# Output stage with four buffers of x and attention rows, 8 KB pieces and token tables turned by TensorE

## What was changed

Three parts of the output stage change, and the layout that feeds it. Attention and x rows get four buffers in place of two, loaded four chunks ahead, and `wo` is loaded once the raw weight buffers are free. `attnT` is laid out by chunk, and a partition takes four consecutive tokens of a chunk (token 4 p + t), so that x, attention rows and the output move in 8 KB contiguous pieces per partition; the stationary operand of the output matmul is read with a stride of four. Since the token order within a chunk is new, the tables `pos` and `wts` are turned at the start of `experts`: four transposes on TensorE, a copy by ScalarE, a store to HBM and four loads of 16-byte pieces, all issued by SyncE ahead of the second block's loads.

```diff
-    attn_d = dram("attnT", (NIT, P, T), f32)
+    attn_d = dram("attnT", (NCH, P, NG, CH), f32)
+    tok_d = dram("of_tokens", (4, NTOK), f32)
...
+
+        tok4 = sb("of_tokens", [P, 4, NCH, TPC], f32)
+        rows_f = sb("rows_of_tokens", [P, 2, NT], f32)
...
-                    sp.dma_start(attn_d[bass.ds(it, 1), :, n * CH:(n + 1) * CH].rearrange("o p t -> (o p) t"),
-                                 ot[:, n % 2, :]).then_inc(ot_out[n % 2], 16)
+                    sp.dma_start(attn_d[bass.ds((it // NG) * CPB + n, 1), :, bass.ds(it % NG, 1), :]
+                                 .rearrange("o p g t -> (o p) (g t)"), ot[:, n % 2, :]).then_inc(ot_out[n % 2], 16)
...
+    turned = sb("of_tokens_turned", [NT, 4, P], f32)
...
     def sync(sp):
+        sp.wait_ge(tok_cp, 1 + UP)
+        sp.dma_start(tok_d.rearrange("s (t q) -> t s q", q=P), turned[:, :, :]).then_inc(tok_out, 16)
+        sp.wait_ge(tok_out, 16 + UP)
+        for s in range(4):
+            sp.dma_start(tok4[:, s, :, :], tok_d[s:s + 1, :].rearrange("o (c p t) -> (o p) c t", p=P, t=TPC))\
+              .then_inc(tok_in, 16)
...
         stages.attention_products_over(dve)
+        nc.vector.tensor_copy(rows_f[:, :, :], pos[:, :, :]).then_inc(rows_cp, 1)
         for q in range(PARTS):
...
         stages.attention_outputs_stored(act)
+        act.wait_ge(tok_tr, 1 + UP)
+        nc.scalar.activation(turned[:, :, :].rearrange("t s q -> t (s q)"), yps[0][0:NT, :], ACT.Copy)\
+            .then_inc(tok_cp, 1)
...
         turn(0, 0, 1)
+        pe.wait_ge(rows_cp, 1 + UP)
+        for s in range(4):
+            src = rows_f[:, s, :] if s < 2 else wts[:, s - 2, :]
+            last = nc.tensor.transpose(yps[0][0:NT, s * P:(s + 1) * P], src, ident_sb[:, :])
+        last.then_inc(tok_tr, 1)
...
     def products_over(engine):
+        engine.wait_ge(tok_in, 4 * 16 + UP)
         engine.wait_ge(y_full, NRUN * RT + UP)
...
 
+    def raw_weights_free(sp):
+        sp.wait_ge(w_lo, NRUN * PARTS + UP)
+
     def rows_stored(engine):
+        engine.wait_ge(tok_in, 4 * 16 + UP)
         for n in range(2):
...
-def combine(nc, scope, ctx, keep, stages, x, woutT, attn_d, ys_d, pos, wts, out):
+def combine(nc, scope, ctx, keep, stages, x, woutT, attn_d, ys_d, tok4, out):
 
     f32, i32 = mybir.dt.float32, mybir.dt.int32
     ALU, ACT = mybir.AluOpType, mybir.ActivationFunctionType
+    BUF = 4
     sb, ps, sem = scope(ctx, "combine", stages.sems, keep)
 
     sem0 = scope(ctx, "combine_pool", keep=keep)[2]
-    gate = [sb(f"moe_gate{n}", [P, TPC, D], f32) for n in range(2)]
-    res = [sb(f"result{n}", [P, TPC, D], f32) for n in range(2)]
-    y1 = [sb(f"first_choice{n}", [P, TPC, D], f32) for n in range(2)]
-    y2 = [sb(f"second_choice{n}", [P, TPC, D], f32) for n in range(2)]
-    sb("skipped", [P, 3, KD, D], f32)
+    gate, res, y1, y2, at, xr = [None] * 2, [None] * 2, [None] * 2, [None] * 2, [None] * BUF, [None] * BUF
+
+    def attention_rows(n):
+        at[n] = sb(f"attn_chunk{n}", [P, NG, CH], f32)
+
+    def x_rows(n):
+        xr[n] = sb(f"x_chunk{n}", [P, TPC, D], f32)
+
 
     wo = sb("wo", [P, NG, D], f32)
-    at = [sb(f"attn_chunk{n}", [P, NG, CH], f32) for n in range(2)]
-    xr = [sb(f"x_chunk{n}", [P, TPC, D], f32) for n in range(2)]
+    attention_rows(2)
+    x_rows(2)
+    attention_rows(3)
+
+    for n in range(2):
+        gate[n], res[n] = sb(f"moe_gate{n}", [P, TPC, D], f32), sb(f"result{n}", [P, TPC, D], f32)
+    y1[0], y2[0] = sb("first_choice0", [P, TPC, D], f32), sb("second_choice0", [P, TPC, D], f32)
+    y1[1] = sb("first_choice1", [P, TPC, D], f32)
+
+    for n in range(2):
+        attention_rows(n)
+        x_rows(n)
+    x_rows(3)
+    y2[1] = sb("second_choice1", [P, TPC, D], f32)
     ix = [sb(f"row_index{n}", [P, 2, TPC], i32) for n in range(2)]
     wt = [sb(f"weights{n}", [P, 2, TPC], f32) for n in range(2)]
     sps = [[ps(f"s_psum{n}_{t}") for t in range(TPC)] for n in range(2)]
     w_in = sem("wo_in")
-    in_ = [sem(f"chunk_in{n}") for n in range(2)]
+    in_ = [sem(f"chunk_in{n}") for n in range(BUF)]
 
     passed = sem("passed")
     idx, got = sem("index_copied"), [sem0(f"gathered{n}") for n in range(2)]
@@ -1507,94 +1553,99 @@
     def free(i):
         return i * TPC + UP
 
+    def chunks(engine):
+
+        with nc.Fori(0, NCH // BUF, engines=bass.OrderedEngineSet([engine.engine]), hint_back_edge=True) as i:
+            for n in range(BUF):
+                yield BUF * i + n, n, i, n % 2, BUF // 2 * i + n // 2
+
+    def load(sp, c, n):
+        sp.dma_start(at[n][:, :, :], attn_d[bass.ds(c, 1), :, :, :].rearrange("o p g t -> (o p) g t"))\
+          .then_inc(in_[n], 16)
+        sp.dma_start(xr[n][:, :, :], x[bass.ds(c * CH, CH), :].rearrange("(p t) d -> p t d", p=P))\
+          .then_inc(in_[n], 16)
+
     def sync(sp):
+        stages.raw_weights_free(sp)
+        sp.dma_start(wo[:, :, :], woutT.rearrange("(k p) o -> p k o", p=P)).then_inc(w_in, 16)
         stages.second_weights_free(sp)
-        sp.dma_start(wo[:, :, :], woutT.rearrange("(k p) o -> p k o", p=P)).then_inc(w_in, 16)
-        with sp.Fori(0, NCH // 2) as i:
-            for n in range(2):
-                c = 2 * i + n
-
-                sp.wait_ge(s_full[n], free(i))
-                sp.wait_ge(add[n], free(i))
+        for n in range(BUF):
+            load(sp, n, n)
+        with nc.Fori(0, NCH // BUF - 1, engines=bass.OrderedEngineSet([sp.engine]), hint_back_edge=True) as i:
+            for n in range(BUF):
+
+                sp.wait_ge(s_full[n % 2], tiles(BUF // 2 * i + n // 2))
                 sp.sem_inc(moved_on, 1)
-                batch, at_t = c // CPB, (c % CPB) * CH
-                sp.dma_start(at[n][:, :, :], attn_d[bass.ds(batch * NG, NG), :, bass.ds(at_t, CH)]
-                             .rearrange("g p t -> p g t")).then_inc(in_[n], 16)
-                sp.dma_start(xr[n][:, :, :], x[bass.ds(c * CH, CH), :].rearrange("(t p) d -> p t d", p=P))\
-                  .then_inc(in_[n], 16)
+                sp.wait_ge(add[n % 2], tiles(BUF // 2 * i + n // 2))
+                sp.sem_inc(moved_on, 1)
+                load(sp, BUF * (i + 1) + n, n)
 
     def gpsimd(pool):
         stages.expert_rows_stored(pool)
-        with pool.Fori(0, NCH // 2) as i:
-            for n in range(2):
-                c = 2 * i + n
-
-                pool.wait_ge(mix[n], free(i))
-                nc.gpsimd.tensor_copy(ix[n][:, :, :], pos[:, :, bass.ds(c * TPC, TPC)]).then_inc(idx, 1)
-                pool.wait_ge(idx, c + 1 + UP)
-                pool.sem_inc(passed, 1)
-                for t in range(TPC):
-                    for m, y in ((0, y1), (1, y2)):
-                        nc.gpsimd.indirect_dma_start(y[n][:, t, :], None, ys_d[:, :],
-                                                     bass.IndirectOffsetOnAxis(ap=ix[n][:, m, t:t + 1], axis=0),
-                                                     bounds_check=NRUN * BLK - 1).then_inc(got[n], 16)
+        for c, n, i, m, u in chunks(pool):
+            pool.wait_ge(mix[m], free(u))
+            nc.gpsimd.tensor_copy(ix[m][:, :, :], tok4[:, 0:2, bass.ds(c, 1), :].rearrange("p s o t -> p s (o t)"))\
+                .then_inc(idx, 1)
+            pool.wait_ge(idx, c + 1 + UP)
+            pool.sem_inc(passed, 1)
+            for t in range(TPC):
+                for s, y in ((0, y1), (1, y2)):
+                    nc.gpsimd.indirect_dma_start(y[m][:, t, :], None, ys_d[:, :],
+                                                 bass.IndirectOffsetOnAxis(ap=ix[m][:, s, t:t + 1], axis=0),
+                                                 bounds_check=NRUN * BLK - 1).then_inc(got[m], 16)
 
     def vector(dve):
         stages.experts_products_over(dve)
-        with dve.Fori(0, NCH // 2) as i:
-            for n in range(2):
-                c = 2 * i + n
-                nc.vector.tensor_copy(wt[n][:, :, :], wts[:, :, bass.ds(c * TPC, TPC)]).then_inc(wt_cp, 1)
-                dve.wait_ge(wt_cp, c + 1 + UP)
-                dve.wait_ge(got[n], (i + 1) * 2 * TPC * 16)
-                for t in range(TPC):
-                    nc.vector.tensor_scalar(y1[n][:, t, :], y1[n][:, t, :], wt[n][:, 0, t:t + 1], None,
-                                            ALU.mult).then_inc(y_w, 1)
-                for t in range(TPC):
-                    dve.wait_ge(y_w, c * TPC + t + 1 + UP)
-
-                    nc.vector.scalar_tensor_tensor(out=gate[n][:, t, :], in0=y2[n][:, t, :],
-                                                   scalar=wt[n][:, 1, t:t + 1], in1=y1[n][:, t, :],
-                                                   op0=ALU.mult, op1=ALU.add).then_inc(mix[n], 1)
-                dve.wait_ge(in_[n], (i + 1) * 32 + UP)
-                dve.wait_ge(o_out[n], i * 16 + UP)
-                for t in range(TPC):
-                    dve.wait_ge(act_d[n], tiles(i, t))
-                    dve.wait_ge(s_full[n], tiles(i, t))
```

(81 more changed lines are left out.)

## The program it belongs to

```python
x = L0_attn_x
xn = _layernorm(x, axis=-1)
s = _L0_attn_ref(xn, L0_attn_W_qkv, L0_attn_W_out)      # causal attention, then o @ W_out.T
g = _silu(_L0_ffn_ref(xn, L0_ffn_router_w, L0_ffn_router_b, L0_ffn_we_gate, L0_ffn_we_up, L0_ffn_we_down))
x = x + s * g
return x
```

```python
# _L0_ffn_ref, cut
topk_weights, topk_indices = jax.lax.top_k(x_flat @ router_w + router_b, k=2)
topk_weights = jax.nn.softmax(topk_weights, axis=-1)
# rows sorted by expert; per expert: (silu(t @ we_gate) * (t @ we_up)) @ we_down
ff_out = ff_out * sorted_weights[:, None]
output_flat = jnp.zeros_like(x_flat).at[sorted_token_idx].add(ff_out)
```

## The kernel as it stood

| | |
|---|---|
| time, median of 3 runs | 4499.39 us (4499.35 to 4504.78) |
| time of the profiled execution | 4498.87 us |
| its span | 4497.2 us |
| granted TensorE clock, mean (1 is full speed) | 0.981 |
| PE busy (matmul) | 4328.0 us, 96% |
| PEld busy (weight load) | 2892.4 us, 64% |
| DVE busy | 2899.1 us, 64% |
| ACT busy | 2341.3 us, 52% |
| POOL busy | 2406.4 us, 54% |
| DMA moved | 702.40 MB, mean 156 GB/s |
| SyncE issues the second expert block's rows, first weights | 2945.65 us, 2947.34 us |
| first expert block's first matmul | 2952.66 us |
| first loads of the output stage issued | 4204.70 us |
| last matmul of the output stage ends | 4489.06 us |

### Its profile

How to read it: one execution, slowest core, us unless ns; L and a number is a source line. 1 busy time by engine, 2 the same in 40 slices (tenths; PEclk the granted TensorE clock), 3 DMA queues, 4 the chain that set the end, 5 groups by cost and what they waited for, 6 DMA issues and landing times. The chain is left out here.

```text
span 4497.2 us, 94966 instructions
## 1 busy us (share of the span) xinstructions
PE 4328.0 (96%) x27284; PEld 2892.4 (64%) x27284; DVE 2899.1 (64%) x5244; ACT 2341.3 (52%) x4728; POOL 2406.4 (54%) x2516
## 2 busy tenths in 40 slices
PE   7999994999999999999999999989999999999888
PEld 5777772555555555555555555479999999999633
DVE  4555556777776777776777776456666666666465
ACT  2222220555555555555555555566666666666311
POOL 2334332888887888887888887821111111111453
PEclk9999995999999999999999999999999999999999
DMA  4554556133432343432333432157777777777697
GB/s 175 191 188 171 183 183 141 58 98 95 102 88 59 94 98 95 102 87 58 96 98 95 102 85 59 67 194 234 234 238 234 235 234 234 238 233 236 217 345 273
DMA packets 361147, 702.40 MB, mean 156 GB/s; under 512 B 37312, under 2 KB 70208, under 8 KB 354496
## 3 DMA queue, kind: packets, MB, share of 16 engines
q1 hardware_dynamic: 288832, 522.40, 39.5%
q0 software_dynamic: 26880, 88.10, 6.1%
q10 hardware_dynamic: 45184, 88.61, 5.3%
HBM read 487.71 MB, written 210.24 MB: 155 GB/s over the span
## 5 line engine op out<-in xcount | busy, mean ns | idle before, releaser
L1051 DVE TENSOR_REDUCE attend_piece_max<-attend_s_psum 128x1 f32<-128x512 f32 (+3 forms) x2560 | 1432.8, 603 | 534.7 <-PE attend_s_psum L1137 520.4
L1109 ACT ACTIVATE attend_probsT<-attend_t_psum 128x512 f32<-128x512 f32 (+3 forms) x2560 | 1237.2, 536 | 967.2 <-PE attend_t_psum L1160 921.4
L1000 POOL TENSOR_TENSOR attend_prob_sums<-attend_probsT 128x512 f32<-128x512 f32 (+1 forms) x1024 | 1212.2, 1214 | 393.1 <-ACT attend_probsT L1109 392.2
L1137 PE MATMUL attend_s_psum<-attend_operands_k_rows,attend_operands_q_rows 96*128 96x512 f32 (+3 forms) x2560 | 1038.3, 409 | 1.2 <-DVE attend_piece_max L1051 1.2
L1160 PE MATMUL attend_t_psum<-attend_operands_q_rows,attend_operands_k_rows 98*128 98x512 f32 (+3 forms) x2560 | 1014.3, 407 | 4.5 <-ACT attend_probsT L1109 2.7
L1326 POOL TENSOR_TENSOR experts_hidden_part<-experts_hidden,experts_hidden_part 128x256 fp32r<-128x256 f32 x284 | 231.5, 815 | 1042.2 <-ACT experts_hidden_part L1378 1042.2
L1306 DVE TENSOR_TENSOR experts_weights_part<-experts_raw,experts_weights_part 128x512 fp32r<-128x512 f32 x852 | 612.6, 751 | 137.2 <-ACT experts_weights_part L1301 120.6
L1160 PEld LDWEIGHTS attend_t_psum<-attend_operands_q_rows,attend_operands_k_rows 98*128 98x128 f32 x2560 | 498.9, 196 | 180.3 <-ACT attend_probsT L1109 104.2
L1170 PE MATMUL attend_o_psum<-attend_probsT,attend_operands_v_blocks 128*32 128x512 f32 (+3 forms) x5120 | 602.5, 543 | 2.7 <-ACT attend_o_sum L1115 2.6
L1137 PEld LDWEIGHTS attend_s_psum<-attend_operands_k_rows,attend_operands_q_rows 96*128 96x128 f32 x2560 | 508.6, 199 | 127.2 <-DVE attend_piece_max L1051 70.2
L1301 ACT ACTIVATE experts_weights_part<-experts_raw 128x512 fp32r<-128x512 f32 x852 | 492.1, 618 | 0.0
(11 more groups left out here) (134 smaller groups left out, 4204.3 us busy)
## 6 DMA issues: line engine op xcount, KB each, us to landing
experts_raw<-in_wg SPq DMA_DIRECT2D x71, 1024.0 KB, 5.1
experts_raw<-in_wu SPq DMA_DIRECT2D x71, 1024.0 KB, 5.2
experts_raw<-in_wd SPq DMA_DIRECT2D x71, 1024.0 KB, 6.2
attend_operands_k_rows<-kT_parts SPq DMA_DIRECT2D x48, 1024.0 KB, 14.2
attend_operands_q_rows<-qT_parts SPq DMA_DIRECT2D x192, 256.0 KB, 5.1
experts_x_rows<-sorted_rows SPq DMA_DIRECT2D x71, 512.0 KB, 7.4
expert_rows<-experts_y_rows ACTq DMA_DIRECT2D x71, 512.0 KB, 7.7
qT_parts<-project_rotated_part SPq DMA_DIRECT2D x128, 256.0 KB
```

The costliest lines, as they stand in the source:

```text
L1000: nc.gpsimd.tensor_tensor(dst, first, pt[:, b % PR, 0:w], ALU.add).then_inc(added, 1)
L1051: nc.vector.tensor_reduce(mx[:, s, h, t, piece:piece + 1], s_ps[i % SU][:, 0:w], AX, ALU.max).then_inc(s_used, 1)
L1109: nc.scalar.activation(pt[:, i % PR, 0:w], t_ps[i % TR][:, 0:w], ACT.Exp, scale=SCALE)\
L1137: last = nc.tensor.matmul(dst[:, 0:w], qt[c][0:KQ, h, t * P:(t + 1) * P], kt[par][0:KQ, h, piece * CH:piece * CH + w], start=piece < c, st ...
```

## Expected

The prediction took TensorE to bound the output stage, ending near 4453 us, with the DMA engines close behind at 4442 us. Its terms were 4499 - 34 (waits) + 12 (tables) = 4477 us, range 4455 to 4508.

## On the chip

Run time stayed within half a per cent, down by 0.22%.

The changed kernel takes 4490.9 us (median of 18 runs, 4485.61 to 4494.22); the kernel before took 4500.55 us beside it. The ratio is 0.9978 (95% interval 0.9971 to 0.9985): faster by 0.22%, 9.65 us, where 22 us were forecast.

A forecast was written before the change was run, and what follows sets the result against it.

The forecast's parts named there:

- TensorE's waits for x: Output stage: 35.0 us of TensorE's idle time, waiting for x and attention rows, would go with four buffers; gain taken 34 us.
- loads that collide with gathers: Output stage: deeper prefetch lets loads collide with gathers; gain taken as 34 us of the 35 us of waits.
- The sum of bytes: Output stage: sixteen chunks of 5.24 MB take the DMA engines 237 us at 354 GB/s, from 4205 to 4442 us.
- The strided weight loads: Output matmuls: stationary operand read at every fourth column; loads of 197 ns beside 451 ns matmul records expected to stay hidden.
- The tables' cost: Start of the expert stage: turned tables send the second block's weights out some 15 us late; 12 us lost.
- The 5 us of slack: Start of the expert stage: roughly 5 us of slack against weights some 15 us late, so 10 us lost, taken as 12.
- The slower case: Table loads: 16-byte pieces cost 143 ns each, 73 us in the queue ahead of the weights, about 4535 us; slower 0.15.

## Looking back

### Why the prediction was wrong: the four buffers gained, the 8 KB pieces took half of it or more back

The main cause: the 8 KB pieces of the loads make the 2 KB pieces of the gathers land late, and with two buffers for gathered rows that paces the output stage. With the loads split into 2 KB pieces by padding and the rest of the change kept, the kernel took 4470.8 us instead of 4490.9, and its output stage 247.4 us instead of 267.0; with four buffers for gathered rows and the 8 KB pieces kept, 4468.0 and 245.1 us.

- **That TensorE's waits for x would go was right.** Before the change TensorE waited 35.0 us for x and attention rows; after it, none. The gain was put at 34 us; the four buffers alone, with pieces and tables as before, gave 28 us (4498.9 to 4471.1 us), 24.5 of them in the output stage. TensorE was then idle for 6.2 us in place of 36.3, and its last matmul ended at 4447.2 us instead of 4489.1. The gain is smaller than that because the end no longer follows TensorE: 22 us passed from its last matmul to the end, 8 us before the change. The chain that ended last then ran through GpSimd, which issues the gathers.

- **The step that failed is what the loads do to the gathers.** The prediction compared TensorE's end (4453 us) with the time the DMA engines need for all bytes (to 4442 us), took TensorE as the limit, and allowed 1 us for loads that collide with gathers (35 us of waits, 34 us taken). It asked whether the engines have time enough, not how long one gather waits its turn. In the changed kernel the engines were less busy than before (89.5% against 94.0%, 4266 to 4440 us), but a gather took 9 us to land instead of 5.5. One round trip of a gather buffer (landing 10.8 us, mixing, eight more gathers) took 30.6 us, with two buffers 15.3 us a chunk, where TensorE needs 14. VectorE's wait for gathers rose from 28.5 to 113.4 us. The sum of bytes also began at 4205 us, while the first gather went out at 4227.6 us before the change and at 4235.7 us after it. The size of the pieces, which the prediction left out of the sum, cost 14 to 20 us, with a late start of the first gathers in it: their indices were copied 10.4 us after the issue of the last expert rows' store, against 7.4 with loads in 2 KB pieces and 4.1 before the change.

- **Why pieces matter.** With loads in 2 KB pieces and the output still in 8 KB, the output landed in 6.0 us instead of 7.6, and x in 18.3 instead of 12.1; with all in 2 KB by padding, the output took 10.0 and x 15.5. In these three kernels the queue with the larger pieces is served faster at the others' cost. With the four buffers alone, all in 2 KB too, the output took 8.1 and x 13.7, so the sizes are not the same in every kernel.
- **Bandwidth is not the limit of the changed kernel.** The same bytes in the same pieces moved at 365 GB/s, not 342, once gathered rows had four buffers. Nor is GpSimd's issuing alone what paces it: with VectorE's last adds left out, 33 us of the gathers' busy time on GpSimd went and 21 us came back as waits for mixed rows, for 11 us of time. It does pace the kernels in which the round trip is mended: with loads in 2 KB pieces GpSimd waits for no mixed rows, copies the indices of a chunk every 13.8 us (4229.8 to 4437.2 us, 15 steps; 14.9 us in the changed kernel), and the chain that ended last runs through its gathers.

- **The strided weight loads were judged rightly.** They went from 197 to 309 ns and stayed hidden (the 451 ns that the prediction set beside them are busy time per matmul; a record lasts 613 ns, as records overlap): with the stride and loads in 2 KB pieces a matmul record took 598 ns, as without the stride.

- **The tables' cost was overrated.** The prediction had the second block's weights go out 15 us late and lost 12 us. They went out 8 us late (2955.27 against 2947.34 us), or 9.7 us counted from the stage's first transposes, which came 1.75 us earlier. The turned copy was ready sooner than the 2952 us assumed, as its store was issued at 2946.32 us, and the table loads landed in 3.9 us each. The 5 us of slack stood in no row; in the changed kernel the 9.7 us of delay cost 3.6 us of stage. From its first transposes to its last matmul the expert stage took 1282.4 to 1284.9 us in the six profiles with the tables, 1278.4 and 1279.4 in the two without: 3 to 6.5 us. The slower case, a 16-byte piece that costs 143 ns and a kernel of 4535 us, did not come about.

Taken together: 28 us gained by the four buffers; about 4.5 us lost to the tables; about 14 us, the rest, lost to the pieces; 9.65 us were measured. The 14 us are a remainder. Padding, which prices the pieces directly, gave back 20 us of time and 19.6 us of output stage; the two agree within the intervals (each is some 6 us wide either way), and the parts need not add up exactly.

### What to carry to other kernels

A transfer in larger pieces can slow its neighbours down: where a queue with large pieces shares the DMA engines with one whose landing something waits for, look at the landing time of the latter, not at the engines' busy share. Before taking out one wait, work out the round trip of the next loop (landing, use, reissue, divided by its buffers); here it was 15.3 us a chunk against 14 us of TensorE and 13.8 us of GpSimd's issuing, and either smaller pieces or two more buffers for gathered rows repaired it. Where a change has several parts, price each one: here one part was worth 28 us and another cost half of that or more.

### What the runs showed of the hardware

- GpSimd's gathers are held by VectorE's adds of two SBUF operands. An undisturbed gather takes 1.01 us on GpSimd; in the changed kernel 15 of 128 took 2.5 to 3.2 us, each ending about 0.9 us after a run of VectorE's four adds of x, and with these adds left out none took over 1.52 us. The Trainium skill, "SBUF — State Buffer", section "Who interferes with whom", says that a VectorE instruction with two SBUF inputs contends with a GpSimd instruction that reads SBUF; the traces agree for the adds of x; a gather takes its row numbers from SBUF. In the kernel before only 2 of 128 gathers took over 2.5 us, and some that lay wholly within such adds still took 1.01 us; why these passed stays open.
- A load of 2,048 pieces of 16 bytes from HBM (32 KB) landed in 3.9 us (median of four).
- A stationary operand read at a stride of 16 bytes loads in 309 ns instead of the 192 ns with four buffers and no stride, and beside matmuls of 512 columns in float32 that stays hidden (598 ns a record in both).
